# Two transposes and two statistics moved in the order of a fused attention and expert kernel

### What does this kernel compute?

```python
def reference(x, ctx, pos, g_xattn, g_ffn, ...):      # x: 16 x 128 x 256, ctx: 16 x 128 x 128
    q = rope((layernorm(x) @ Wq).reshape(b, n, 32, 8), pos)
    k, v = split(ctx @ Wkv)                            # 32 heads of 8
    logits = einsum('bqhd,bkhd->bhqk', q, rope(k, pos)) / sqrt(8)
    attn = einsum('bhqk,bkhd->bqhd', softmax(logits), v)
    x = x + tanh(g_xattn) * (attn @ Wout + bout)
    h = layernorm(x)                                   # the second norm
    w = router_weights(h, Wr, temperature)             # sigmoid zone, else the two best of 8 experts
    for e in range(8):                                 # experts 0 and 1 with low-rank additions
        mid = silu(h @ Wg[e]) * (h @ Wu[e])
        x = x + tanh(g_ffn) * w[..., e] * (mid @ Wd[e])
    return x
```

### What does the change do?

On TensorE, the transpose of the first half's maxima goes behind the products of quarter two, next to the transposes of the attention output; that of the second half goes behind `attend(b, 2)`, next to the projections. On VectorE, `variance2` goes behind the maximum of quarter two, and at the end `mid_product(0, 1)` goes ahead of the last batch's statistics and variance. No instruction is added or removed.

```diff
@@ -1079,7 +1079,6 @@
                     row_max(f, 1)
                 if live(r):
                     stats2_of(r)
-                    variance2(r)
                 if i == 1:
                     dve.wait_ge(d_gate, 48)
                     nc.vector.reciprocal(HIT[:, 0:1], TEMP[:]).then_inc(inv_temp, 1)
@@ -1087,6 +1086,8 @@
                     nc.vector.tensor_scalar(HIT[:, 1:2], HIT[:, 0:1], 0.5, None, ALU.mult).then_inc(inv_temp, 1)
                 if live(f):
                     row_max(f, 2)
+                if live(r):
+                    variance2(r)
                 if i == 1:
                     shift1(3)
                 if final:
@@ -1234,9 +1235,9 @@
             h2_low(PAIRS - 2)
             a_low(B - 1)
             mid_product(0, 0)
+            mid_product(0, 1)
             stats2_of(B - 1)
             variance2(B - 1)
-            mid_product(0, 1)
             mid_low(0, 0, 0)
             mid_low(0, 1, 0)
             mid_product(1, 0)
@@ -1517,8 +1518,8 @@
                     router_logits(0)
                 logits_t(b, 1)
                 if live(f):
+                    logits(f, 2)
                     transpose_m(f, 0)
-                    logits(f, 2)
                 if live(t):
                     transpose_o(t)
                 attend(b, 0)
@@ -1543,9 +1544,9 @@
                 logits_t(b, 3)
                 if live(f + 1):
                     logits(f + 1, 0)
+                attend(b, 2)
                 if live(f):
                     transpose_m(f, 1)
-                attend(b, 2)
                 if q_pair(i) is not None:
                     project_q(q_pair(i), 1)
                 if live(t):
```

### Where does the old version spend its time?

How to read it: one execution, slowest core, us unless ns; L and a number is a source line. 1 busy time by engine, 2 the same in 40 slices (tenths; PEclk the granted TensorE clock), 3 DMA queues, 4 the chain that set the end, 5 groups by cost and what they waited for, 6 DMA issues and landing times.

```text
span 456.9 us, 11484 instructions
## 1 busy us (share of the span) xinstructions
PE 436.7 (96%) x4440; PEld 361.3 (79%) x4440; DVE 295.5 (65%) x550; ACT 221.2 (48%) x391; POOL 214.6 (47%) x245
## 2 busy tenths in 40 slices
PE   5878999999999999899999999999999999999996
PEld 5756767777776666678888889888898898888986
DVE  6888688999998863276665546445455464454544
ACT  4556588888878885554323232232332322322221
POOL 6273889978987564676280150240330460540000
PEclk9898599999999999999999999999999999999999
DMA  9524022022022200040001020020020000000022
GB/s 236 192 77 151 2 74 71 5 74 68 8 73 72 74 4 2 0 139 0 1 1 70 0 70 1 0 70 0 0 69 0 1 0 0 1 0 2 1 92 92
DMA packets 18454, 20.49 MB, mean 45 GB/s; under 512 B 5097, under 2 KB 17129, under 8 KB 18409
## 3 DMA queue, kind: packets, MB, share of 16 engines
q1 hardware_dynamic: 16344, 19.84, 13.2%
q10 hardware_dynamic: 2064, 0.02, 0.3%
HBM read 11.30 MB, written 2.10 MB: 29 GB/s over the span
## 4 chain that ended last, share of the span: by engine, by line
PE 77%; DVE 8%; POOL 6%; issue 5%; ACT 2%; DMA 1%; SPq 0%; DVEq 0%; POOLq 0%; ACTq 0%
PE PS L1306 62%; PE PS L1434 4%; DVE MX L1017 3%; PE PS L1392 2%; PE PS L1418 2%; PE PS L1445 1%; POOL WL L451 1%; DVE SM L1009 1%; PE PS L1475 1%; PE PS L1451 1%; DVE SM L1012 1%; DMA X<-in_x 1%; PE PS L1405 1%; DMA QK<-Q 1%; POOL X L417 1%
## 5 line engine op out<-in xcount | busy, mean ns | idle before, releaser
L1200 DVE TENSOR_TENSOR SM<-SM,PS 128x512 f32<-128x512 f32 x64 | 43.7, 686 | 105.3 <-PE PS L1306 62.9
L859 ACT ACTIVATE SM<-PS 128x512 f32<-128x512 f32 x64 | 38.1, 599 | 138.7 <-PE PS L1306 138.7
L1306 PE MATMUL PS<-H2H,WH 128*128 128x512 f32 x256 | 100.7, 393 | 1.3 <-DVE SM L1200 1.3
L1306 PE MATMUL PS<-H2L,WH 128*128 128x512 f32 x256 | 100.0, 391 | 0.0
L1306 PE MATMUL PS<-H2H,WL 128*128 128x512 f32 x256 | 99.9, 390 | 0.0
L1017 DVE TENSOR_REDUCE MX<-PS 128x8 f16<-128x1024 f32 x64 | 78.0, 1219 | 12.4 <-PE PS L1392 11.6
L712 ACT ACTIVATE E<-PS 128x1024 f32<-128x1024 f32 x64 | 65.4, 1022 | 15.1 <-PE PS L1418 13.9
L1306 PE MATMUL PS<-WL,MH 128*128 128x256 f32 x256 | 71.6, 280 | 0.0
L1306 PE MATMUL PS<-WH,MH 128*128 128x256 f32 x256 | 71.6, 280 | 0.0
L1306 PE MATMUL PS<-WH,ML 128*128 128x256 f32 x256 | 71.4, 279 | 0.0
L469 POOL TENSOR_SCALAR WH<-WS 128x512 fp32r<-128x512 f32 x18 | 26.8, 1491 | 70.3 <-PE PS L1306 69.7
(11 more groups left out here) (176 smaller groups left out, 704.3 us busy)
## 6 DMA issues: line engine op xcount, KB each, us to landing
WS<-in_Wexp SPq DMA_DIRECT2D x8, 768.0 KB, 4.6
QK<-K SPq DMA_DIRECT2D x24, 128.0 KB, 2.1
QK<-Q SPq DMA_DIRECT2D x24, 128.0 KB, 2.1
out<-X SPq DMA_DIRECT2D x8, 256.0 KB, 2.2
X<-in_x SPq DMA_DIRECT2D x3, 512.0 KB, 6.6
CTX<-in_ctxT SPq DMA_DIRECT2D x1, 768.0 KB, 7.8
X<-in_x SPq DMA_DIRECT2D x2, 256.0 KB, 4.5
QK<-MT SPq DMA_DIRECT2D x32, 4.0 KB
```

The lines of the kernel that those rows point to most:

```text
L859: nc.scalar.activation(SIL[:, c, :], PS[:, c, :], ACT.Silu).then_inc(silu_done, 1)
L1200: nc.vector.tensor_tensor(MID[:, c, :], SIL[:, c, :], PS[:, 2 + c, :], ALU.mult).then_inc(m_done, 1)
L1306: last = mm(dst, s, m, start=n == 0, stop=n == len(ops) - 1)
```

### What were the times without the change?

| what | value |
|---|---|
| time, median of 3 runs | 456.54 us (456.52 to 458.86) |
| the profiled execution | 458.68 us, span 456.9 us |
| TensorE matmul busy | 436.7 us (96%) |
| VectorE busy | 295.5 us (65%) |
| ScalarE busy | 221.2 us (48%) |
| GpSimd busy | 214.6 us (47%) |
| attention, 70 to 142 us of the span (sum of the stretches) | TensorE 70.65 of 72.0 us, VectorE 67.53 us |
| 180 to 208 us | TensorE 26.45 of 28.0 us |
| 208 to 450 us | TensorE 242.0 of 242.0 us |

### What did the forecast say?

In the attention loop TensorE and VectorE were taken as both nearly full, handing one pair of PSUM banks back and forth. The sum was 456.54 - 0.7 - 1.2 = 454.6 us, 8 times in 10 between 453.3 and 456.2 us.

### Did it help?

The kernel needs nearly the same time, 0.43% less.

The changed kernel takes 0.9957 of the time of the kernel before, with a 95% interval of 0.9939 to 0.9974 (22 runs of each; medians 456.49 and 458.11 us). Of 458.11 us that is 1.97 us, between 1.2 and 2.8 us.

A forecast was written before the change was run, and what follows sets the result against it.

The forecast's parts named there:

- 0.7 us for the attention loop: Attention loop: 0.15 us earlier maximum less 0.10 us for the variance leaves 0.05 us a step, 0.7 us over 14 steps.
- 1.2 us for the end of attention: End of attention: TensorE's 1.34 us wait for the first expert group's second product goes; most of it lasts, 1.2 us.
- The size of the exchange: Attention loop: products of quarter two go ahead of the transpose, so VectorE's maximum of quarter two starts about 0.15 us earlier.
- The price of the variance: VectorE in the loop: the 0.18 us variance now stands behind the maximum, where nothing is waited for; counted as 0.10 us.
- The second transpose: TensorE in the loop: the other transpose, behind the attend products instead of ahead of them, counted as nothing.
- The feared slowdown: Loop: variance 1.22 us later delays GpSimd's second norm, 0.3 us a step, ending at 459.5 us; slower by over 0.5%: 0.05.
- the expert part: From about 208 us on: TensorE has no gaps, so what is won before stays won.

### Why was the prediction right in its sum and wrong in its parts?

The forecast was 0.42% less time (454.6 of 456.54 us); 0.43% was measured (0.9957). The sum came out, but its two terms were 0.7 us for the attention loop and 1.2 us for the end of attention, and the traces show 1.64 and 0.66 us. One was too small and the other too large, so that the sum came this close is luck.

**The main cause of the gain** is the exchange of one transpose with one set of products on TensorE. The transpose of the first row maxima went behind the products of the next quarter of the logits, for which VectorE waits, instead of ahead of them. With that exchange alone in the old kernel, the loop took 115.65 us instead of 117.07, and the kernel 0.9954 of its time (0.9924 to 0.9983). The forecast had named this mechanism: the products go ahead of the transpose, so VectorE's next maximum starts sooner.

**The size of the exchange was too small.** The forecast took 0.15 us a step, the time between the start of the transpose and that of the products. That fits one kind of step (from 1.85 to 1.70 us between the two maxima). In the other kind it is 0.24 us (from 1.96 to 1.72), because there the transpose itself had started late. The maximum ahead of it ended at 111.67 + 1.23 = 112.90 us and the transpose started at 113.04, 0.14 us later; in the first kind it started 0.05 us behind that end (104.14 against 102.88 + 1.21). The products of the second logits stand ahead of it in TensorE's list, and they had started at 112.72 us. In the changed kernel the next products start 0.05 us behind the end of the maximum in both kinds of step (111.95 and 103.20 us), so there the maximum releases them and TensorE's list holds them back no longer. Of the 0.24 us, 0.15 are the transpose and 0.09 its late start.

Behind a set of eight such products, TensorE starts the next set of eight 0.23 us after the first (111.95 - 111.72), but a transpose over all 128 rows 0.32 us after it (113.04 - 112.72). This does not come from the two sets running side by side, although they use different rows of the array (32 and 31 at a time): two sets on the same rows start 0.23 us apart as well (110.24 - 110.01), and the operation behind both follows 0.56 us after the first of them here (112.28 - 111.72) and 0.55 us there (110.56 - 110.01). Elsewhere in the loop, where two sets on different rows are free to start together, their records do interleave (L1419 second logits, L1393 logits), and the operation behind them follows after 0.36 us (107.77 - 107.41):

```profile
107.41 0.23 PE L1419 MATMUL PS<-QK 32*128 32x128 f16 x2
107.44 0.23 PE L1393 MATMUL PS<-QK 31*128 31x128 f16 x2
107.47 0.22 PE L1419 MATMUL PS<-QK 32*128 32x128 f16 x2
```

The Trainium skill, "TensorEngine Tiling (Array Packing)", Key Properties, says that different tiles can load and multiply in parallel and that a change of the tiling mode drains the engine. By that rule the trace agrees where the records interleave, and on the way into the transpose (0.32 against 0.23 us). On the way out of it no extra time shows: the next operation starts 0.15 us behind the transpose whether it uses 31 rows (113.19 - 113.04) or 128 (112.43 - 112.28). That a drain makes the 0.09 us is argued and was not tested.

**The price of the variance was not there.** The forecast charged 0.10 us a step because the variance moved to a place where VectorE waits for nothing. It does cost 0.09 us at that place. But in the changed kernel VectorE's next wait, ahead of the first maximum of the following batch, is for TensorE, and it is 0.30 us with the variance put back in its old place and 0.22 us with it in the new one. With the variance put back, the changed kernel's two steps took 17.13 us instead of 17.16, and its loop 115.58 instead of 115.43. So this part of the change neither brings nor costs anything that matters, and an engine that was 94% busy (67.53 of 72.0 us) still had room for 0.09 us. The exchange brought the maxima of two steps 0.15 + 0.24 = 0.39 us closer; of this two steps kept 17.40 - 17.16 = 0.24 us. With the variance put back they kept 17.40 - 17.13 = 0.27 us, and that wait took the rest: it had been 0.17 us before and grew to 0.30. In the changed kernel the variance of two steps fills that room.

**Not all of the loop's gain lies in the steps followed here.** Over the eight steps from the second batch's statistics on, the changed kernel is 0.97 us shorter (68.42 instead of 69.39 us), 0.12 us a step where the forecast had 0.05. The other 0.67 us lie in the last steps of the loop (47.01 instead of 47.68 us). The exchange alone brought 0.32 us of them; what happens there was not followed.

**The end of attention kept too little.** The forecast was right that the wait of 1.34 us for the first expert group's second product goes; counted from the last output projection, TensorE reached the last router logits 2.02 us sooner. It was wrong that most of it would last, because it took the router to hang on TensorE alone. GpSimd's comparisons of the experts now end later than VectorE wants them (2.43 us of waiting), and the copy that TensorE needs for the last router transpose stands on VectorE behind sums that wait for GpSimd. Counted in the same way, VectorE takes the comparisons only 0.69 us sooner than before (16.03 instead of 16.72 us), and TensorE then waits 1.42 us for the copy. With the moved product alone in the old kernel, 0.63 us were gained; with the copy also put ahead of the sums in the changed kernel, that wait was gone and 1.17 us more were kept.

**The rest held.** The second transpose, moved behind the attend products, was counted as nothing: with the variance put back in the changed kernel, which leaves both transposes moved, the loop took 115.58 us, and with the first transpose alone moved 115.65 us. The feared slowdown, through GpSimd starting the second norm one maximum later, did not come: in the stretch from 68 to 180 us GpSimd's waits for the variance grew from 3.6 to 6.7 us, and the loop did not lengthen. And the expert part took the same time, 249.69 and 249.62 us.

### What carries over to other kernels?

Before costing an instruction that is moved on a busy engine, look for that engine's next wait in the same round: if another engine ends it, the cost can end there too, as the 0.09 us of the variance did. Put products for which another engine waits ahead of an operation whose result is wanted later, and count not only that operation but also how late it starts itself: here 0.15 us and, in every second step, 0.09 us more. When a wait is taken away late in a stage, follow the list of every engine to the next join. Here a copy that could have gone at once stood behind sums that another engine released, and that order gave back most of the gain.

### What did the runs show of the hardware?

The granted clock of TensorE in the first 68 us was 0.87 before, 0.90 in the changed kernel, and 0.85 and 0.92 in the runs with the variance put back and with the first transpose alone; the same eight products took 0.63 us in one place and 0.39 us in another. Starts at the second batch's statistics ranged from 67.68 to 70.98 us over the six kernels, more than the whole gain. A change of 2 us in such a kernel is read better from stretches at the full clock than from the spans.

GpSimd's smallest operations became longer beside a subtraction of two SBUF tensors on VectorE. In the changed kernel they took 0.19 and 0.57 us with VectorE idle, and 0.55 and 0.91 us when they started while VectorE's two subtractions ran from 191.40 us on (timeline of both engines):

```profile
185.70 0.19 POOL L435 TENSOR_TENSOR NW<-MV,EPSC 128x1 f32<-128x1 f32 x1
...
185.97 0.57 POOL L437 TENSOR_TENSOR NW<-NW,NHALF 128x1 f32<-128x1 f32 x1
...
191.40 1.26 DVE L1207 TENSOR_TENSOR ML<-SM,MH 128x512 fp32r<-128x512 f32 x2
...
191.57 0.55 POOL L435 TENSOR_TENSOR NW<-MV,EPSC 128x1 f32<-128x1 f32 x1 [0.76 <-DVE MV L1048]
...
192.19 0.91 POOL L437 TENSOR_TENSOR NW<-NW,NHALF 128x1 f32<-128x1 f32 x1
```

The four kernels with the moved product all show 0.55 and 0.91 us there; before, with the subtractions later, it was 0.19 and 0.57 us. Beside a subtraction that reads PSUM and SBUF (L1053 from 114.32 us on) the first of the two took 0.20 us. The 0.36 + 0.34 = 0.70 us lie on the path to the router's ranking; no run shows what the end of attention would take without them. The Trainium skill, "Trainium Architecture — The Big Picture", What this means for kernel authors, says that VectorE and GpSimd share one pair of SBUF ports under an exclusive lock. By that rule the trace agrees: the two subtractions last from 191.40 us to about 192.6, some 0.6 us each, and the two small operations, started at 191.57 and 192.19 us, grew by about what was left of the one beside them, 0.36 and 0.34 us.
